# A vision tower on one core: norms, quotients, weight loads and gate roots put in other places

## The edit

Five things are put elsewhere. The third and fourth input norms keep their statistics on VectorE, and GpSimd refines the root and scales the rows. The quotient of a half tile's sums goes ahead of the lower part of the next values on VectorE. The weights of queries, keys and values are loaded by halves, all first halves before the second ones. The roots of the outer norm in the second mixture are worked in one piece after the first expert's rows, with five filling matmuls on TensorE beside them. In the second routing, half of the third tile's scatter is issued before the last norm.

```diff
-        def outer_roots(dve, st, part, w, ready):
-            v, y, x = outer_var[:], outer_rstd[:], outer_work[:]
-            if part == 0:
-                st.step(nc.vector.tensor_scalar(w, mv[:, :, 1], *ONCE, ALU.add, ALU.mult))
...
+        def outer_roots(st):
+            v, y, w = outer_var[:], outer_rstd[:], outer_work[:]
+            st.step(nc.vector.tensor_scalar(v, mv[:, :, 1], *ONCE, ALU.add, ALU.mult))
+            st.step(nc.vector.tensor_scalar(y.bitcast(I32), v.bitcast(I32), -0.5, float(RSQRT_MAGIC), ALU.mult, ALU.add))
+            st.step(nc.vector.tensor_tensor(w, y, y, ALU.mult))
+            st.step(nc.vector.tensor_tensor(w, w, v, ALU.mult))
+            st.step(nc.vector.scalar_tensor_tensor(y, w, -3.0, y, ALU.add, ALU.mult))
+            st.step(nc.vector.tensor_tensor(w, y, y, ALU.mult))
+            st.step(nc.vector.tensor_tensor(w, w, v, ALU.mult))
+            st.step(nc.vector.scalar_tensor_tensor(w, w, -40.0 / 3.0, w, ALU.add, ALU.mult))
+            st.step(nc.vector.scalar_tensor_tensor(y, w, 80.0, y, ALU.add, ALU.mult))
...
-        def norm_pool(pool, own, t):
-            pool.wait_ge(outer_guess, t + 1)
+        def norm_pool(pool, own, t, which=1):
+            if which == 0:
+                pool.wait_ge(guess_ready, t + 1)
+            else:
+                pool.wait_ge(outer_guess, t + 1)
             refine(nc.gpsimd, newton[:, 1, :], own.step, t, own.step)
-            norm_apply(nc.gpsimd, t, h, xn, ln_done[1])
+            norm_apply(nc.gpsimd, t, h, xn, ln_done[which])
...
-            pool.wait_ge(landed, 16)
+            if w != "o" and g:
+                pool.wait_ge(w1_ld, 48)
+            else:
+                pool.wait_ge(landed, 16)
...
+            behind = None
             for step, t, g in order0():
...
+                elif step == "v" and (t, g) != (0, 0):
+                    behind = t, g
                 elif (step, t, g) in LOWS:
...
+                    fill_low_dve(step, t, g)
...
+                    if behind is not None and g % 2:
+                        fill_low_dve("v", *behind)
+                        behind = None
...
                 elif step == "norm":
                     dve.wait_ge(emb_h, t + 1)
-                    norm_tile(dve, st, t, h, xn, ln_done[0])
+                    norm_stats(dve, st, t, h, guess_ready)
+                    st.guesses += 1
...
             split_first_pe(pe, m, 0, 0, before=False, narrow=False)
+            if L == 1:
+                busy_pe(5, 5)
             turn_rows(1, 1)
...
             rows_of(0, first_rows)
+            if L == 1:
+                outer_roots(st)
+                gaps_dve(st, outer_rstd)
             split_hidden_dve(dve, m, 0)
...
-                rows_out(n - 1, n - 2 if L == 1 and n >= 2 else None)
+                rows_out(n - 1)
...
-            for w, d, s in ((wq0, wq0_d, wq0_ld), (wk0, wk0_d, wk0_ld), (wv0, wv0_d, wv0_ld), (wo0, wo0_d, wo0_ld)):
-                sp.dma_start(w, d).then_inc(s, 16)
+            for half in range(2):
+                f = slice(half * F0 // 2, (half + 1) * F0 // 2)
+                for w, d, s in ((wq0, wq0_d, wq0_ld), (wk0, wk0_d, wk0_ld), (wv0, wv0_d, wv0_ld)):
+                    sp.dma_start(w[:, :, f], d[:, :, f]).then_inc(w1_ld if half else s, 16)
+            sp.dma_start(wo0, wo0_d).then_inc(wo0_ld, 16)
...
                 if n == 1:
                     weights0_pool(pool, *W0_LOWS[-1])
+                    norm_pool(pool, own, 2, 0)
+                if n == 3:
+                    norm_pool(pool, own, 3, 0)
...
             norm(2)
+            scatter(pool, 1, 2, xin, (0,))
             norm(3)
-            scatter(pool, 1, 2, xin)
+            scatter(pool, 1, 2, xin, (1,))
             scatter(pool, 1, 3, xin)
```

More of the change, by code:

```diff
@@ L749, in attn0_dve, with fill_low_dve @@
             causal = const[:, C_CAUSAL:C_CAUSAL + P].unsqueeze(1).unsqueeze(1).to_broadcast([P, 2, 2, P])
+            def fill_low_dve(step, t, g):
+                fill = FILL[step, t, g]
+                dve.wait_ge(fill_taken, fill + 1)
+                src = ps[:, 1 + fill % 2, :]
+                if step == "v":
+                    high, low = (v0_parts[t % 2][:, i, 8 * g:8 * g + 8, 0:DH0] for i in range(2))
+                    src = src.rearrange("p (a b) -> p a b", b=DH0)
+                else:
+                    high, low = (oT_parts[:, i, 4 * g:4 * g + 4, :].rearrange("p c t -> p (c t)") for i in range(2))
+                nc.vector.tensor_tensor(low, src, high, ALU.subtract).then_inc(fill_low, 1)
+            behind = None
             for step, t, g in order0():
@@ L798, in attn0_dve, with scatter @@
                     slots_dve(dve, st, 0, t)
-        def scatter(pool, layer, t, src):
+        def scatter(pool, layer, t, src, which=range(2)):
             pool.wait_ge(slot_ready[layer], t + 1)
@@ L804, in scatter @@
                 pool.wait_ge(zeroed, 8 * 16)
-            for k in range(2):
+            for k in which:
                 nc.gpsimd.indirect_dma_start(slots_d, bass.IndirectOffsetOnAxis(ap=slot[:, k, t:t + 1], axis=0),
@@ L1022, in last_rows_dve, with rows_out_dve @@
                 nc.vector.tensor_tensor(low[0:count], rows, high[0:count], ALU.subtract).then_inc(last_low_ready, 1)
-        def rows_out_dve(dve, m, n, s, out_free, st=None, part=None):
+        def rows_out_dve(dve, m, n, s, out_free):
             R = m.rows
@@ L1030, in rows_out_dve @@
                 ins = nc.vector.tensor_copy(ye[0:CT, s, 1, :], ps[0:CT, 6, D:2 * D])
[L1031 to L1035, removed]
+            ins.then_inc(m.z_taken, 1)
         width = [nc.tensor.shape_register(s) for s in range(2)]
@@ L1240, in rows_of, with rows_out @@
                 split_rows_in_dve(dve, m, n, n % 2, vec[:, n, :], rows)
-            def rows_out(n, part=None):
-                rows_out_dve(dve, m, n, n % 2, 32 * (n // 2) + 32, st, part)
+            def rows_out(n):
+                rows_out_dve(dve, m, n, n % 2, 32 * (n // 2) + 32)
             cols_dve(L)
             rows_of(0, first_rows)
+            if L == 1:
+                outer_roots(st)
+                gaps_dve(st, outer_rstd)
             split_hidden_dve(dve, m, 0)
@@ L1385, in norms @@
                 mm.then_inc(norm_full, 1)
-            pe.wait_ge(w1_ld, 16)
+            pe.wait_ge(w1_ld, 48 + 16)
             busy_pe(4, 10)
```

## What the kernel has to compute

```python
h = tok(x, tok_weight)                       # [2 x 256] tokens x 256, patches times weight
h = h + attn0(_layernorm(h), Wq, Wk, Wv, Wo)
h = h + ffn0(_layernorm(h), gate, w1, w2, w3)
h = h + attn1(_layernorm(h), wq, wk, wv, wo, rf)
h = h + ffn1(_layernorm(h), Wg, alpha, ln_w, ln_b, fc1_w, fc1_b, fc2_w, fc2_b)

def _layernorm(x, axis=-1, eps=1e-05):
    m = jnp.mean(x, axis=axis, keepdims=True)
    v = jnp.var(x, axis=axis, keepdims=True)
    return (x - m) / jnp.sqrt(v + eps)

def attn0(x, Wq, Wk, Wv, Wo):                # 16 heads of 64, sequences of 16 tokens
    sim = einsum('bhid,bhjd->bhij', q, k) * 64 ** -0.5
    sim = 50.0 * jnp.tanh(sim / 50.0)
    attn = softmax(where(causal, sim, min))
    return einsum('bhij,bhjd->bhid', attn, v) @ Wo.T

def ffn1(x, ...):                            # two of eight experts for each token
    logits = xf @ Wg
    top_vals, top_idx = jax.lax.top_k(logits, 2)
    gate_score = jax.nn.softmax(top_vals, axis=-1)
    for e in range(8):
        hdn = _layernorm(xf, ln_w[e], ln_b[e])
        a = jax.nn.gelu(hdn @ fc1_w[e] + fc1_b[e], approximate=True)
        out = out + (a @ fc2_w[e] + fc2_b[e]) * comb[:, e:e + 1]
```

## Baseline

| what | before |
|---|---|
| median of 3 runs (lowest to highest) | 388.93 us (385.66 to 390.81) |
| the profiled execution, and its span | 390.38 us, 388.2 us |
| busy in the span: TensorE, VectorE, ScalarE, GpSimd | 85%, 60%, 45%, 57% |
| TensorE busy from 26 to 34 us, granted clock from 30 to 34 us | 4.41 of 8 us, 0.88 |
| TensorE busy from 38 to 46 us, granted clock from 42 to 46 us | 5.23 of 8 us, 0.66 |
| granted clock from 34 to 38 us, and from 46 to 50 us | 0.69, 0.50 |
| TensorE busy from 60 to 90 us (steady part of the first attention) | 27.03 of 30 us |
| TensorE, GpSimd busy, DMA share from 330 to 340 us (second mixture) | 8.22, 9.45 of 10 us, 0.97 |

### Its profile

One profiled execution on the slowest core, in us unless ns is written; L12 is line 12 of the kernel. 1 busy time (PEld: TensorE's weight loads), 2 busy tenths in 40 slices (PEclk: granted clock), 3 DMA queues, 4 the chain that ended last, 5 costly groups with the idle time before them and its releaser, 6 DMA issues.

```text
span 388.2 us, 9620 instructions
## 1 busy us (share of the span) xinstructions
PE 330.8 (85%) x3696; PEld 278.5 (72%) x3725; DVE 231.4 (60%) x703; ACT 174.2 (45%) x454; POOL 221.6 (57%) x156
## 2 busy tenths in 40 slices
PE   7996788888799999988839999999998799888813
PEld 4875577776578999987814976878885689777701
DVE  2757636676475666666607908678787345667505
ACT  1154335454224454544402358767732456555410
POOL 0594445757449899999960006601435256977530
PEclk9998799999899999999985999999999899999965
DMA  8999900003105999996038300000000569997121
GB/s 297 413 388 409 357 3 3 29 2 91 47 21 153 360 377 361 373 363 220 22 107 305 130 0 2 0 2 2 29 29 27 170 228 294 329 294 235 57 71 54
DMA packets 27045, 64.57 MB, mean 166 GB/s; under 512 B 3392, under 2 KB 8960, under 8 KB 24320
## 3 DMA queue, kind: packets, MB, share of 16 engines
q1 hardware_dynamic: 25472, 59.89, 43.2%
q0 software_dynamic: 1536, 4.20, 3.5%
HBM read 54.70 MB, written 9.37 MB: 165 GB/s over the span
## 4 chain that ended last, share of the span: by engine, by line
PE 48%; POOL 16%; DVE 14%; ACT 7%; issue 7%; DMA 4%; another core or an unknown queue 3%; SPq 0%; POOLq 0%; DVEq 0%
POOL area_q L1287 9%; POOL area_w L1300 6%; PE ps L1538 4%; PE ps L1550 3%; PE ps L1755 3%; PE ps L1049 3%; PE ps L1524 3%; PE ps L1051 3%; PE ps L1050 3%; DMA wslot<-blob_dram 2%; PE ps L624 2%; PE ps L1401 2%; PE ps L577 2%; PE ps L579 1%
## 5 line engine op out<-in xcount | busy, mean ns | idle before, releaser
L1049 PE MATMUL ps<-xeT,wslot 128*128 128x0 bf16 (+1 forms) x384 | 69.3, 221 | 8.1 <-DVE hid L1161 5.5
L1050 PE MATMUL ps<-xeT,wslot 128*128 128x0 bf16 (+1 forms) x384 | 69.0, 221 | 0.0
L1300 POOL TENSOR_TENSOR area_w<-wslot 128x2048 bf16<-128x2048 f32 (+2 forms) x18 | 51.0, 2842 | 12.8 <-DMA wslot<-blob_dram 12.7
L1287 POOL TENSOR_TENSOR area_q<-wslot 128x2048 bf16<-128x2048 f32 x16 | 57.4, 3601 | 0.4 <-DMA wslot<-blob_dram 0.3
L1287 POOL TENSOR_TENSOR area_w<-wslot 128x1024 bf16<-128x1024 f32 x16 | 30.0, 1892 | 42.0 <-DVE area_q L1443 34.0
L1161 DVE TENSOR_TENSOR hid<-ps,hid 128x160 bf16<-128x160 f32 x112 | 35.1, 320 | 26.1 <-ACT hid L1118 25.1
L1051 PE MATMUL ps<-xeT,area_q 128*128 128x0 bf16 (+1 forms) x256 | 45.5, 221 | 0.0
L1049 PEld LDWEIGHTS ps<-xeT,wslot 128*128 128x128 bf16 x384 | 37.5, 98 | 10.3 <-DVE hid L1161 5.9
L1049 PE MATMUL ps<-hid,wslot 128*128 128x0 bf16 (+1 forms) x224 | 40.3, 222 | 0.8 <-POOL area_w L1300 0.7
L1050 PE MATMUL ps<-hid,wslot 128*128 128x0 bf16 (+1 forms) x224 | 40.3, 222 | 0.0
L1051 PE MATMUL ps<-hid,area_w 128*128 128x0 bf16 (+1 forms) x224 | 40.2, 222 | 0.0
(11 more groups left out here) (242 smaller groups left out, 960.3 us busy)
## 6 DMA issues: line engine op xcount, KB each, us to landing
wslot<-blob_dram SPq DMA_DIRECT2D x32, 1024.0 KB, 7.5
wslot<-blob_dram SPq DMA_DIRECT2D x16, 512.0 KB, 5.0
slots_dram<-hid SPq DMA_DIRECT2D x8, 544.0 KB, 11.8
xe<-slots_dram SPq DMA_DIRECT2D x14, 128.0 KB, 4.4
slots_dram<-ye SPq DMA_DIRECT2D x14, 128.0 KB, 4.4
area_x<-x_dram SPq DMA_DIRECT2D x4, 384.0 KB, 5.8
area_w<-wq_dram SPq DMA_DIRECT2D x1, 1024.0 KB, 8.7
area_w<-wk_dram SPq DMA_DIRECT2D x1, 1024.0 KB, 10.7
```

The costliest lines, as they stand in the source:

```text
L1049: nc.tensor.matmul(out, w_high[:, s, high_at:high_at + P], x_high, start=first, stop=False)
L1050: nc.tensor.matmul(out, w_high[:, s, high_at:high_at + P], x_low, start=False, stop=False)
L1287: nc.gpsimd.tensor_tensor(half_of(w_low1[L][:, s, :], L, half), half_of(wslot[:, s, :], L, half), half_of(w_high[:, s, :], L, half), ALU.s ...
L1300: ins = nc.gpsimd.tensor_tensor(w_low2[:, s, part], wslot[:, s, both], w_high[:, s, both], ALU.subtract)
```

## On the chip

Run time went down by 4.0%.

| | before | after |
|---|---|---|
| median of 10 runs (lowest to highest) | 389.69 us (384.34 to 393.79) | 371.65 us (369.37 to 374.13) |
| profiled execution, its span | 390.38 us, 388.2 us | 372.22 us, 370.3 us |

The ratio is 0.9604, with a 95% interval from 0.9551 to 0.9657: about 15.4 us of 389 us. (An execution over 1.5% above the fastest of its kernel counts as slow and is left out of ratios but not of medians, so the medians differ by more, 18.0 us.) The range of the prediction was 372 to 386 us: the median lies 0.35 us under it, and the ratio, applied to the 388.93 us from which the forecast was reckoned, gives 373.5 us.

A forecast was written before the change was run, and what follows sets the result against it. TensorE, busiest in the first attention, stands still for late VectorE quotients; GpSimd and DMA are nearly full in the second mixture. Savings of 4.5 + 3.5 + 1.5 - 3 + 2.5 + 0.7 = 9.7 us give 379 us, range 372 to 386.

The forecast's parts named there:

- the 3 us that GpSimd was to take back: First attention: two norms of about 3 us each on GpSimd, ahead of attention weights TensorE needs soon, cost 3 us.
- the clock: Between 30 and 50 us: with TensorE standing still less, the granted clock of 0.50 to 0.88 gives back some 1.5 us.
- the roots: Second mixture: roots run while TensorE waits for scattered rows; 2.5 of 3.5 us saved, GpSimd and DMA being nearly full.
- The hold of VectorE by GpSimd: First attention: input norms ended by GpSimd leave VectorE's queue, saving 4.5 of 6.0 us waited ahead of value products.
- The quotient ahead of the values' lower part: First attention: quotient no longer behind the values' lower part, saving 3.5 of 5.5 us waited ahead of transposes.
- The halves: Start of kernel: loads by halves change nothing, as TensorE is busy with the embedding until 18.1 us.
- The earlier scatter: Second routing: issuing part of the scatter earlier gives about 0.7 us.

## Looking back

### Why the prediction was right in direction and too small

Forecast were 379 us and 9.7 us less; measured were 371.65 us and a ratio of 0.9604, some 15.4 us less. The direction and the places were right. The largest error in the sum is the 3 us that GpSimd was to take back and did not; next come the clock and the roots, each about 2 us too small. The main cause of the gain is that VectorE no longer waits on GpSimd's long instructions ahead of quotients that TensorE needs: the value products' waits for them fell from 6.0 to 0.4 us, and with GpSimd's two subtractions cut into four pieces each, and nothing else changed, the kernel before took 384.29 us in place of 388.54. The second is the roots' new place.

**The hold of VectorE by GpSimd: right, and the largest part.** Of the 6.0 us that the value products waited for quotients, 4.5 were forecast as saved and 5.6 went. The scaling of 256 values took VectorE 2.91 us and ended when GpSimd's subtraction did; free, it takes 0.41 us. With the two subtractions issued in four pieces each, and nothing else changed in the kernel before, it took 0.53 and 0.55 us and ended 0.16 and 0.14 us behind the end of the first piece; the ratio was 0.9855 (0.978 to 0.9929). With all of the change but the norms put back on VectorE, 378.53 us; the same with the pieces, 372.67 us, level with the changed kernel. So moving the norms is worth what it frees VectorE from, and not the steps that it takes off its queue. The size is less sure than the cause: of the 5.9 us between these two runs up to 3.1 us are clock lost at 22 to 30 us in the one trace and not in the other, which the pieces do not explain. The Trainium skill, "SBUF — State Buffer", "Who interferes with whom", states that VectorE and GpSimd share one pair of ports as an exclusive lock, for which whoever comes second blocks until the other's instruction is over. The traces agree: 2.91 us beside one instruction of 3.59 us, 0.53 us among pieces of about 1.02 us.

**What GpSimd would take back: this step failed.** The forecast took 3 us off for two norms of about 3 us each in GpSimd's queue ahead of attention weights. In the changed kernel the first of them ran from 30.49 to 33.70 us, and GpSimd then stood idle for 0.64 us until VectorE's masked weights came; TensorE's waits for its attention weights, 1.4 us before, are no longer in the list. The second norm and the subtraction behind it did delay GpSimd: masked weights that were ready at 41.21 us were taken up at 43.70, but TensorE's list shows no wait for them. The forecast set the norms' full length against TensorE without placing them between two arrivals. A part of the cost shows in other runs: with the norms alone moved, those waits were 2.4 us, and the kernel took 381.82 us, a ratio of 0.9884 (0.9833 to 0.9934); with the whole change but the weights loaded whole they were 1.2 us.

**The quotient ahead of the values' lower part: right, its size open.** TensorE's waits ahead of the transposes fell from 5.5 to 1.0 us, where 3.5 us were forecast. Alone on the kernel before, this order gave 385.93 us, a ratio of 0.9954 (0.9918 to 0.999), about 1.8 us. Its trace shows where a part went: the transposes' waits fell to 1.0 us there too, but TensorE now waited 1.6 us for VectorE's subtraction of a transposed output and 1.0 us for its one-hot rows, which it had not done before; 4.5 - 2.6 = 1.9 us. VectorE's work was put in another order, and a part of the wait went along with it. The same two waits are in the changed kernel. The one for one-hot rows is the hold by GpSimd once more: in the changed kernel an instruction that makes them took 1.08 us in place of 0.38 and ended at 78.67 us, 0.17 us behind GpSimd's subtraction of attention weights (77.39 to 78.50). Undone in the changed kernel, the waits were 7.4 us and the ratio 0.962 (0.9521 to 0.9719), which does not tell its worth from zero.

**The clock: mis-sized.** Some 1.5 us were forecast. Between 30 and 50 us the kernel before had 4 us each at 0.88, 0.69, 0.66 and 0.50 of full clock: 0.48 + 1.24 + 1.36 + 2.00 = 5.1 us short of full clock. The changed kernel was short by 0.68 + 1.00 = 1.7 us, at 22 to 30 us. The difference is 3.4 us, part of it laid over the waits themselves.

**The halves: "change nothing" was wrong in the mechanism, and about right in the time.** They make the DMA queue issue the last small constants at 14.26 us in place of 8.97, and TensorE waits 2.1 us for them. Loaded whole, the kernel took 370.3 us, a ratio of 0.9504 (0.9432 to 0.9576) beside 0.9604 (0.9551 to 0.9657).

**The roots: the mechanism was right, the term too small.** 2.5 of the 3.5 us of waits were counted, on the ground that GpSimd and the DMA are nearly full in the second mixture. They did not bind: the stage shortened by more than the waits. From its first 32-bit product to its last split product the mixture took 54.7 to 55.5 us in five traces with the roots at the start, and 59.7 to 63.4 us in five with them behind result rows; the pair before and after differs by 4.5 us. With the roots alone put back the kernel took 375.74 us in the median of four, 4.1 us above 371.65, but the two lower executions are only 1.1 us above it in the mean; the stage's length shows the gain, the kernel's time does not yet. The gain is more than 3.5 us, and the clock rose with it (0.98 before, 1.00 after in this stage). Part of the old cost was the same hold: a multiplication of 4 values a row, 0.16 us when free, took 1.47 us from 335.06 us and ended at 336.53, where GpSimd's instruction begun at 333.76 with 2.75 us ended (336.51). The same section of the Trainium skill, "Who interferes with whom" in "SBUF — State Buffer", states that a VectorE instruction with two inputs in SBUF also contends with a GpSimd instruction that reads SBUF; the trace agrees, with 1.47 us in place of 0.16. At the start of the mixture the eleven steps took 2.4 us (288.29 to 290.67) and delayed nothing that the traces show.

**The earlier scatter.** From the ready slots to the start of the last scatter it was 2.6 us before (298.13 to 300.71) and is 1.5 us after (286.22 to 287.76); the wait for expert rows fell from 1.5 to 0.4 us. The forecast of 0.7 us fits, though the stage ahead of the mixture did not get shorter (93.6 and 94.1 us).

**Not forecast:** the first mixture, untouched, was 3.4 us shorter in the profiled pair. Its length ran from 94.4 to 98.4 us over ten traces. Over the ten microseconds before the next stage's projections the clock was 0.50 to 0.57 in the five traces with 96.1 to 98.4 us, the kernel before among them, and 0.70 to 0.77 in the five with 94.4 to 95.7 us, the changed kernel among them. No single part of the change sorts them, and this length goes with how the clock falls there. All three traces in which GpSimd's whole subtractions still held the norms are among the longer five, so a share of the change is not excluded. It is one reason why the profiled pair differs by 18 us where the ratio gives 15.4.

**Still open:** norms 4.5 us (2.6 to 6.5) and order 1.8 us (0.4 to 3.2), each by itself, and the roots, 4.5 us by the stage's length in the profiled pair, are 10.8 us of 15.4. With the upper ends of the two intervals it would be 14.2 us, so most of the rest may be noise; it may also lie in what norms and order give together, in the scatter and in the clock, and no run splits it.

### What to carry to other kernels

Where an instruction of VectorE takes several times its usual length, look for the GpSimd instruction that ends when it does. Cutting that one into four pieces shortened the hold from 2.5 us to about 0.1 for 0.5 us of GpSimd's time, and without moving any work; what was left of it ended with the piece that was running. Small dependent steps belong where an engine waits for a transfer, not between a result and the bank that the next matmul waits for. And before a moved piece of work is charged for its length, place it between the arrivals that its new engine waits for.

### What the runs showed of the hardware that was not expected

- VectorE gets in between back-to-back GpSimd instructions: begun at 28.78 us amid four pieces that ran from 28.12 to 32.20 us without a gap, its scaling was over in 0.53 us, 0.16 us behind the end of the first piece. It does not wait for GpSimd's queue to empty.
- The steps of one value a row (0.15 to 0.28 us each) kept their length beside GpSimd's 3.59 us instruction; of the norm only the scaling from SBUF to SBUF was held. Reading PSUM does not by itself keep an instruction free: the one that makes one-hot rows reads PSUM too and took 1.09 us in place of 0.38 beside GpSimd (67.97 us, before).
- What a wait of 2 to 3 us early on costs in clock differs from trace to trace. From 22 to 30 us, with waits for the constants of 2.1, 2.2, 2.4, 2.8 and 2.8 us, five traces were 1.7, 0.0, 2.9, 1.7 and 3.1 us short of full clock.
- Six DMAs of 512 KB in two runs a partition took the issuing queue 5.2 us (4.15 to 9.33), where three of 1 MB took 1.4 us (4.15 to 5.60; 1.7 us in the kernel before).
